# One block for a gated MLP and its experts: scatters spread between shared tiles, loops written out

## The chip, the cores and the metric

The kernel runs on one core of a Trainium2 chip. The metric is device time in microseconds (us); the median of several runs counts. A profile is one further execution, taken by the hardware profiler. Engines are TensorE (PE; its weight loads stand apart as PEld), VectorE (DVE), ScalarE (ACT), GpSimd (POOL) and SyncE (SP), which issues most transfers. "SPq" or "POOLq" in a row is the instruction queue of that engine.

## The reference

A tower of one layer over 4 x 1024 tokens of width 192, all in float32, batch in, batch out:

```
x  = token_table[ids] + segment_table[seg] + sinusoids        # embedding
x1 = x + attention(x)        # rms norm, 12 heads of 16, linear attention with decay and rotary angles
h  = x1 + gated_mlp(x1)      # rms norm, (silu(x w1) * (x w2)) w3, hidden width 512
s  = layer_norm(h) @ gate_w + gate_b                # 16 experts
out = h + expert_0(h) + sum over the 3 best of experts 1..15 of weight * expert_e(h)
expert_e(h) = layer_norm(gelu(h @ fc1[e])) @ fc2[e]           # 192 -> 384 -> 192
```

Expert 0 is shared: every token goes through it. The other fifteen are routed, three to a token, so 4096 x 3 rows have to be sorted by expert.

## The kernel before

The 4096 tokens are 32 tiles of 128. There are four stages, each a function with one block of instructions per engine. At the end of a block every engine drains and meets the others before the next block starts: `prepare` (embedding, folding of weights), `attend` (32 tiles), `ffn` (the gated MLP, the choice of experts and the sorting, in 8 groups of 4 tiles) and `experts`.

Each stage is a software pipeline of steps: step n handles stage 0 of tile n, stage 1 of tile n-1, and so on. `run_steps` writes the first turn and the last steps out straight and puts the steps between in a hardware loop (`Fori`) with register addresses; `all_steps` writes every step out. `attend` loops turns 1 to 7 of four tiles each; `ffn` loops turns 2 and 3 of two groups each; `experts` is written out already.

**Sorting.** A table in HBM, `x_rows`, has a region of rows for each expert. The region of expert 0 is filled in token order by plain transfers (L1339, on SP). For the routed experts VectorE works out a slot for each token and choice, and POOL sends the rows by indirect transfers of 128 rows each (L1376): 12 a group, 96 in all. `ffn` ends when all of them have landed.

**Experts.** There are 142 tiles of work: 8 shared ones (step 0 to 7), then 110 routed ones, then the other 24 shared ones. For a tile SP loads rows of `x_rows` with a transposing transfer (L1919, into `exT`); TensorE multiplies by the expert's first weights (L2059), ScalarE applies the gelu (L2116), VectorE takes statistics (L2320) and the low half of a split, TensorE transposes (L2092) and multiplies by the second weights (L2072). POOL makes the reciprocal root of the variance (`eva` L1976, `ers` L1984), VectorE or ScalarE scales, and for a routed tile POOL scatters the result to its tokens (`y_tok`, L1988).

Which rows and which expert a routed tile has is a table that the kernel works out itself, ahead of the first step: TensorE counts (L1998), VectorE makes numbers of tiles, places and padding (L2171 to L2197), TensorE turns the table (L2001, L2002), and VectorE packs it for the registers (L2203 to L2215). An expert's last tile is partly empty, so 128 zero rows are put behind every region: one plain transfer (L1950) and 15 indirect ones (L1952), all on POOL ahead of its first step. SP's first routed load waits for the table (`t_ok`) and for the zero rows (`t_padded`); ahead of it in SP's queue stand the eight shared loads and six transfers of bias rows (L1878).

A softmax of the scores is a chore of VectorE in steps 3, 4 and 9 to 11, with two exponentials on ScalarE in step 6, which need another function table than the gelu.

At the end the three expert outputs of a token are fetched, weighted and added (`merge`, L1961, L1964), and stored.

Of the kernel before, what the change touches and what calls it, by code (L numbers as in the profile page):

```python
# [39 lines left out]
P = 128  # L40
# [28 lines left out]
def done(i, n=1, k=0):  # L69

    return i * n + k + 1 + PRIME
# [88 lines left out]
def program(nc, x, seg, tok_table, seg_table, ln_w, w_comp, w_qkv, w_reso, qn_w, kn_w, w_outgate,  # L160
# [5 lines left out]
    with ExitStack() as top:  # L166
# [59 lines left out]
        ffn(nc, sbuf, sems, prime, bank, locals())  # L226
        experts(nc, sbuf, sems, prime, bank, locals())
# [653 lines left out]
def attend(nc, sbuf, sems, prime, bank, v):  # L881
# [4 lines left out]
    with ExitStack() as ctx:  # L886
# [42 lines left out]
        def pipeline(eng, step):  # L929
            run_steps(eng, step, NT, 4)  # L930
# [323 lines left out]
def ffn(nc, sbuf, sems, prime, bank, v):  # L1254
    v = named("Shared", v)
    NH = HID // P
    with ExitStack() as ctx:
# [14 lines left out]
        xp = sbuf(ctx, "xp", [P, 2, G, XW], F16)  # L1272
# [14 lines left out]
        slot_i = sbuf(ctx, "slot_i", [P, 2, G, TOPK], I32)  # L1287
# [23 lines left out]
        block = ctx.enter_context(nc.Block())  # L1311

        def pipeline(eng, step, last=2):
            run_steps(eng, step, NG, last, width=2)
# [28 lines left out]
        def _(pool):  # L1345
# [6 lines left out]
            def step(tile):  # L1352
# [16 lines left out]
                if tile(3):  # L1369

                    i, half, j = tile(3)
                    wait_alone(pool, s.f_int, done(i))
                    pool.wait_ge(s.f_lo, done(i))
                    for b in range(G):
                        for k in range(TOPK):
                            pool.indirect_dma_start(  # L1376
                                v.x_rows, bass.IndirectOffsetOnAxis(ap=slot_i[:, half, b, k:k + 1], axis=0),
                                xp[:, half, b, :], None).then_inc(f_send[half], 16)
# [366 lines left out]


def experts(nc, sbuf, sems, prime, bank, v):
    v = named("Shared", v)
    with ExitStack() as ctx:
# [10 lines left out]
        r_of = sbuf(ctx, "r_of", [1, TILES // 2, 2])  # L1760
        r_pack = sbuf(ctx, "r_pack", [1, TILES // 2], I32)
# [35 lines left out]
        stackT = sbuf(ctx, "stackT", [P, NT // 2, P], F16)  # L1797
# [3 lines left out]
        s = sems("t_cnt", "t_chain", "t_shared", "t_table", "t_turned", "t_ok", "t_all", "t_pad", "t_zero", "t_padded",  # L1801
# [15 lines left out]
        block = ctx.enter_context(nc.Block())  # L1817
# [3 lines left out]

        TURN_TO = LAST // W
# [44 lines left out]
        def _(sp):  # L1867
            prime(sp, *own["sp"])
            sp.wait_ge(s.t_shared, 1)
# [26 lines left out]

            def load_rows(pair):
# [9 lines left out]
            def step(tile):  # L1907
                if tile(0):
                    n, k, turn = tile(0)
                    if isinstance(n, int) and n == SHARED_FIRST:  # L1910
                        bias_rows()
                        sp.wait_ge(s.t_ok, 1)
                        sp.wait_ge(s.t_padded, E * 16)
                    if not (isinstance(n, int) and n >= LAST):
                        if tile.slot % 2 == 0:
                            load_rows(tile.turn * (W // 2) + tile.slot // 2)
                        if not (isinstance(n, int) and n < W):
                            wait_alone(sp, s.e_h, done(n) - W)
                        sp.dma_start(xT[:, k], v.x_rows[bass.ds(rows_at[tile.slot % 2], P), :],  # L1919
                                     transpose=True).then_inc(e_in[k], 16)  # L1920
# [21 lines left out]
        def _(pool):  # L1942
# [23 lines left out]
            def step(tile):  # L1966
                if tile(0):
# [28 lines left out]
        def _(pe):  # L1996
            prime(pe, *own["pe"])
            pe.matmul(SIDE[:, 256:256 + E], v.ones, v.chosen[:], start=True, stop=True).then_inc(s.t_cnt, 1)  # L1998
            pe.wait_ge(s.t_table, 1)
            for k in range(2):  # L2000
                mm = pe.matmul(SIDE[0:1, k * P:(k + 1) * P], table[:, k:k + 1], v.ident, start=True, stop=True)  # L2001
            pe.matmul(SIDE[:, 256:256 + P], table_e[:], v.ident, start=True, stop=True).then_inc(s.t_turned, 1)  # L2002
# [96 lines left out]
        def _(act):  # L2099
# [9 lines left out]
            def step(tile):  # L2109
# [24 lines left out]
                if tile.now == 6:  # L2134
# [14 lines left out]
        def _(dve):  # L2149
# [10 lines left out]
            def pack_rows(first, last):  # L2160
                two = slice(first // 2, last // 2)
                link(dve.scalar_tensor_tensor(r_pack[:, two], r_of[:, two, 1], 1024.0, r_of[:, two, 0], ALU.mult, ALU.add))

            link(dve.memset(e_row[:], 0.0))
            for at_tile, first, n in ((0, 0, SHARED_FIRST), (LAST, SHARED_FIRST, NT - SHARED_FIRST)):
                link(dve.tensor_copy(r_flat[:, at_tile:at_tile + n], v.rows[0:1, first:first + n]))
                pack_rows(at_tile, at_tile + n)
            dve.sem_inc(s.t_shared, 1)

            dve.wait_ge(s.t_cnt, 1)  # L2170
            link(dve.tensor_copy(count[:], SIDE[:, 256:256 + E]))  # L2171
            link(dve.scalar_tensor_tensor(pad_f[:], v.rows[:, 0:E], float(REGION), count[:], ALU.mult, ALU.add))
            link(dve.tensor_scalar(pad_f[:], pad_f[:], v.lpos[:, NG:NG + 1], None, ALU.add))
            dve.tensor_copy(pad_i[:], pad_f[:]).then_inc(s.t_pad, 1)

            link(dve.tensor_scalar(count_i[:], count[:], float(P - 1), None, ALU.add))
            link(dve.tensor_scalar(count_i[:], count_i[:], P.bit_length() - 1, None, ALU.logical_shift_right))
            link(dve.tensor_copy(tiles[:], count_i[:]))
            link(dve.memset(onesE[:], 1.0))
            link(dve.tensor_tensor_scan(ends[:], onesE[:], tiles[:], 0.0, ALU.mult, ALU.add))  # L2180


            i_col = v.lpos[:, NG:NG + 1]
            link(dve.tensor_scalar(past[:, 0, :], ends[:, 1:E], i_col, None, ALU.is_le))
            link(dve.tensor_tensor(past[:, 1, :], past[:, 0, :], tiles[:, 1:E], ALU.mult))
            link(dve.tensor_reduce(sums[:], past[:], AX.X, ALU.add))

            link(dve.tensor_scalar(used[:], ends[:, E - 1:E], i_col, None, ALU.is_gt))
            link(dve.tensor_scalar(sums[:, 0:1], sums[:, 0:1], used[:, 0:1], 1.0, ALU.mult, ALU.add))
            link(dve.tensor_scalar(sums[:, 1:2], sums[:, 1:2], i_col, used[:, 0:1], ALU.subtract, ALU.mult))  # L2190
            link(dve.tensor_scalar(sums[:, 1:2], sums[:, 1:2], -float(P), None, ALU.mult))
            link(dve.tensor_scalar(used[:], used[:], -float((E - 1) * REGION), float((E - 1) * REGION), ALU.mult, ALU.add))
            link(dve.tensor_tensor(sums[:, 1:2], sums[:, 1:2], used[:], ALU.add))
            link(dve.tensor_copy(table[:, 0:1], sums[:, 0:1]))
            link(dve.scalar_tensor_tensor(table[:, 1:2], sums[:, 0:1], float(REGION), sums[:, 1:2],
                                          ALU.mult, ALU.add))
            link(dve.tensor_copy(table_e[:], sums[:, 0:1].broadcast_to([P, P])))  # L2197
            dve.sem_inc(s.t_table, 1)
            dve.tensor_copy(b2s[:, 0, :], v.B2[:]).then_inc(s.c_b2, 1)
            dve.wait_ge(s.c_b2, 1)  # L2200
            dve.tensor_tensor(b2s[:, 1, :], v.B2[:], b2s[:, 0, :], ALU.subtract).then_inc(s.c_b2, 1)
            dve.wait_ge(s.t_turned, 1)
            link(dve.tensor_copy(e_row[:, W - 5 + SHARED_FIRST:W - 5 + LAST], SIDE[0:1, 0:RT]))  # L2203
            link(dve.memset(packs_f[:], 0.0))
            for j in reversed(range(5)):
                both = e_row[:, j + W - 8:j + W - 8 + TURNS * W].rearrange("p (q w) -> p q w", w=W)[:, :, 0:6:5]
                link(dve.scalar_tensor_tensor(packs_f[:], packs_f[:], 16.0, both, ALU.mult, ALU.add))
            link(dve.tensor_copy(packs[:], packs_f[:]))
            link(dve.tensor_scalar(r_flat[:, SHARED_FIRST:LAST], SIDE[0:1, P:P + RT], 1.0 / P, None, ALU.mult))
            pack_rows(SHARED_FIRST, LAST)  # L2210
            dve.sem_inc(s.t_ok, 1)
            link(dve.tensor_copy(e_all[:, SHARED_FIRST:LAST], SIDE[:, 256:256 + RT]))
            dve.sem_inc(s.t_all, 1)
            link(dve.tensor_scalar(spills[:], v.rows[:, 0:TILES], float(P), 1.0 + TOPK * NB * L, ALU.mult, ALU.add))
# [189 lines left out]
```

## Time and profile before

| | us |
|---|---|
| median of 3 runs | 1057.88 (1057.08 to 1059.85) |
| profiled execution, its time | 1060.04 |
| its span, first to last instruction | 1058.3 |
| TensorE busy in the span | 820.9 (78%) |
| VectorE busy | 745.2 (70%) |
| POOL busy | 692.9 (65%) |
| ScalarE busy | 585.0 (55%) |

Busy time is the time in which an engine executes; register, branch, semaphore and transfer-issuing instructions don't count, except POOL's indirect transfers, which do. The granted clock is a share of TensorE's full speed. A timeline row gives the start, the length, and in brackets how long the engine had been idle and what ended that.

### The profile page before, as it was taken

What the parts mean: (1) busy time and instruction counts of PE and PEld (TensorE: products, weight loads), DVE (VectorE), ACT (ScalarE), POOL (GpSimd) and SP (SyncE); (2) the same over time, 40 slices, a digit from 0 to 9 for tenths busy, and PEclk for the clock granted to TensorE, in tenths of its full rate; (3) what the DMA queues carried; (4) which work ended last, traced back from release to release, by engine and by line L of the source; (5) the groups of instructions that cost most, each with busy time, mean ns of one, the idle gap of its engine ahead of it and who ended that gap; (6) DMA issues with size and microseconds to landing.
All of it is one profiled execution on the core that took longest, in us unless ns stands there. A gap on an engine that the chain in (4) does not pass through costs nothing. (4 is left out here: it accounts for less than half of the span.)

```text
span 1058.3 us, 26288 instructions
## 1 busy us (share of the span) xinstructions
PE 820.9 (78%) x7323; PEld 584.0 (55%) x7323; DVE 745.2 (70%) x2386; ACT 585.0 (55%) x1327; POOL 692.9 (65%) x944
## 2 busy tenths in 40 slices
PE   2898458888888888579978840479999999999761
PEld 1465337676667777435555530256666666666541
DVE  4599748888888888356777850467877776767872
ACT  2588624444444444265665420257777777777872
POOL 5788056777777777201677675637777777778795
PEclk9999759999999999679999975689999999999996
DMA  6971000000000000010232232325454555541672
GB/s 131 263 197 28 2 1 2 1 0 0 0 0 0 0 0 1 18 29 21 104 112 101 83 134 85 116 61 99 111 108 116 113 112 117 113 108 43 198 212 74
DMA packets 129403, 79.68 MB, mean 75 GB/s; under 512 B 87387, under 2 KB 122807, under 8 KB 129303
## 3 DMA queue, kind: packets, MB, share of 16 engines
q1 hardware_dynamic: 116186, 49.74, 19.2%
q0 software_dynamic: 12256, 28.66, 9.7%
q8 instruction: 47, 0.77, 0.3%
q14 instruction: 54, 0.43, 0.2%
q10 hardware_dynamic: 860, 0.08, 0.1%
HBM read 26.92 MB, written 32.83 MB: 56 GB/s over the span
## 5 line engine op out<-in xcount | busy, mean ns | idle before, releaser
L2072 PE MATMUL bank<-W,hT 128*128 (+1 forms) x1278 | 133.8, 250 | 32.6 <-ACT hT L2124 13.5
L2072 PEld LDWEIGHTS bank<-W,hT 128*128 128x128 f16 x1278 | 99.2, 98 | 79.8 <-issue 40.5
L2320 DVE BATCH_NORM_STATS2 est<-h 128x6 f32<-128x384 f32 x142 | 79.3, 558 | 81.7 <-ACT h L2116 81.0
L974 POOL TENSOR_TENSOR rn<-ms,neghalf 128x24 f32<-128x24 f32 x32 | 133.3, 4167 | 3.3 <-POOL ms L971 1.2
L1988 POOL DMA_INDIRECT y_tok<-y,dest_i x110 | 120.4, 1095 | 21.6 <-issue 21.6
L2059 PE MATMUL bank<-W,exT 128*128 (+1 forms) x590 | 119.9, 335 | 7.1 <-issue 4.0
L1376 POOL DMA_INDIRECT x_rows<-xp,slot_i x96 | 95.5, 995 | 34.7 <-issue 27.6
L2116 ACT ACTIVATE h<-bank 128x384 f32<-128x384 f32 x142 | 69.3, 488 | 50.6 <-PE bank L2059 49.5
L2124 ACT ACTIVATE hT<-bank 128x384 f16<-128x384 f16 x142 | 69.3, 488 | 41.1 <-PE bank L2092 33.7
L1495 PE MATMUL bank<-xnT,w 96*128 96x512 f16 x384 | 88.2, 389 | 2.0 <-ACT xnT L1468 2.0
L1984 POOL TENSOR_TENSOR ers<-eva,neghalf 128x1 f32<-128x1 f32 x142 | 81.3, 572 | 12.1 <-POOL eva L1976 0.5
L2322 DVE SCALAR_TENSOR_TENSOR hp<-h,hp 128x384 f16<-128x384 f32 x142 | 81.7, 576 | 0.0
L2059 PEld LDWEIGHTS bank<-W,exT 128*128 128x128 f16 x590 | 53.2, 99 | 44.3 <-issue 23.6
L2119 ACT ACTIVATE hp<-h 128x384 f16<-128x384 f32 x142 | 74.3, 523 | 4.5
L2092 PE MATMUL bank<-ident,hp 128*128 128x128 f16 x852 | 71.9, 221 | 1.9 <-DVE hp L2322 1.9
L1150 DVE TENSOR_TENSOR att<-bank,mats 128x384 f32<-128x384 f32 x128 | 65.2, 551 | 2.3 <-PE bank L1056 1.7
L1056 PE MATMUL bank<-qkT 16*128 16x128 f32 x768 | 60.7, 289 | 5.9 <-issue 2.8
L1495 PEld LDWEIGHTS bank<-xnT,w 96*128 96x128 f16 x384 | 38.2, 101 | 46.5 <-issue 4.0
L1976 POOL TENSOR_SCALAR eva<-emv 128x1 f32<-128x1 f32 x142 | 28.0, 197 | 53.3 <-DVE emv L2334 42.4
L1056 PEld LDWEIGHTS bank<-qkT 16*128 16x128 f32 x768 | 48.6, 188 | 20.1 <-issue 18.7
L2092 PEld LDWEIGHTS bank<-ident,hp 128*128 128x128 f16 x852 | 54.9, 99 | 4.5 <-DVE hp L2322 2.3
L1045 PE MATMUL bank<-wlat,latT 128*128 128x384 f16 x192 | 39.0, 343 | 19.1 <-issue 10.9
(326 smaller groups left out, 1985.5 us busy)
## 6 DMA issues: line engine op xcount, KB each, us to landing
x1buf<-y_tok SPq DMA_DIRECT2D x32, 288.0 KB, 3.6
x_rows<-xp SPq DMA_DIRECT2D x8, 512.0 KB, 3.0
W<-in_L_ffn_fc_w SPq DMA_DIRECT2D x14, 288.0 KB, 6.6
out<-hbuf SPq DMA_DIRECT2D x32, 96.0 KB, 2.2
W<-in_L_ffn_fc_w SPq DMA_DIRECT2D x14, 192.0 KB, 4.6
W<-in_L_ffn_fc_w SPq DMA_DIRECT2D x28, 96.0 KB, 4.9
exT<-x_rows SPq DMA_TRANSPOSE x118
y_tok<-y,dest_i POOLq DMA_INDIRECT x110
```

Of the source, the lines that this page charges most:

```text
L974: pool.tensor_tensor(rn[:], ms[:], v.neghalf[:, 0:NQ], ALU.pow).then_inc(s.a_rn, 1)
L1056: mm = pe.matmul((S0, S1)[jj][:, g * P:(g + 1) * P], qkT[r, 1, g * P:(g + 1) * P], qkT[r, 0, g * P:(g + 1) * P], start=True, stop=True)
L1376: pool.indirect_dma_start(v.x_rows, bass.IndirectOffsetOnAxis(ap=slot_i[:, half, b, k:k + 1], axis=0), xp[:, half, b, :], None).then_inc(f ...
L1495: mm = pe.matmul(dst[:], w12[:, a, q, cols], xnT[:, c, q, :], start=(m == 0 and q == 0), stop=(m == 2 and q == 1))
L1984: pool.tensor_tensor(rs[:, k:k + 1], va[:, k:k + 1], v.neghalf[:, 0:1], ALU.pow).then_inc(s.e_rs, 1)
L1988: pool.indirect_dma_start(v.y_tok, bass.IndirectOffsetOnAxis(ap=dest_i[:, k:k + 1], axis=0), y[:, k % 4, :], None).then_inc(e_out[k % 4], 16)
L2059: mm = pe.matmul(HP[m][:, 0:FH], rows_of(n, k)[0:rows, c, :], w[0:rows, b, :], start=(j == 0), stop=(j == len(PACKED) - 1))
L2072: mm = pe.matmul(YP[m][:, 0:D], hT[:, m, a, c * P:(c + 1) * P], w[:, b, c, :], start=(j == 0 and c == 0), stop=(j == 2 and c == FK - 1))
L2092: mm = pe.transpose(half_bank(dst, FH)[:, c * P:(c + 1) * P], hp[:, m, a, c * P:(c + 1) * P], v.ident16[:])
L2119: act.activation(hp[:, m, 0, :], h[:, m, :], ACT.Copy, scale=HS).then_inc(s.e_hi, 1)
L2320: dve.bn_stats(st[:, m, :], h[:, m, :]).then_inc(s.e_st, 1)
L2322: dve.scalar_tensor_tensor(hp[:, m, 1, :], h[:, m, :], HS, hp[:, m, 0, :], ALU.mult, ALU.subtract).then_inc(s.e_lo, 1)
```

## The change

`ffn` and `experts` now share one block: no draining and meeting between them, and one at the end for both. Waits on single semaphores take that place. The buffers `xp` and `slot_i` of the scatters outlive `ffn`.

- The 12 scatters of the last group move from `ffn` into the first six steps of `experts` on POOL, two ahead of each step's `eva` and `ers`. The wait for all scatters moves to SP, ahead of its first routed load.
- The zero rows move from POOL's indirect transfers to SP: 16 plain transfers, 15 of them with a row number loaded into a register, between the shared loads and the bias rows.
- VectorE's work on the table is cut into portions: the counts ahead of step 0, then one portion at the end of each of the steps 0 to 4 and 6. TensorE turns the table at the start of step 6. The softmax chores move from steps 3 and 4 to 7 and 8, the exponentials from step 6 to 8.
- Shared loads have fixed addresses; rows of the table are loaded for routed tiles only.
- The loops of `attend` and `ffn` are written out (`all_steps`); SP's own loop in `ffn` stays.

```
-        ffn(nc, sbuf, sems, prime, bank, locals())
-        experts(nc, sbuf, sems, prime, bank, locals())
+        xp = sbuf(top, "xp", [P, 2, G, XW], F16)
+        slot_i = sbuf(top, "slot_i", [P, 2, G, TOPK], I32)
+        with nc.Block() as block:
+            sent = ffn(nc, sbuf, sems, prime, bank, locals())
+            experts(nc, sbuf, sems, prime, bank, locals())
...
         def pipeline(eng, step):
-            run_steps(eng, step, NT, 4)
+            all_steps(step, NT, 4, 4)
...
         def pipeline(eng, step, last=2):
-            run_steps(eng, step, NG, last, width=2)
+            all_steps(step, NG, last, 2)
...
+        def send_row(pool, half, b, k):
+            pool.indirect_dma_start(
+                v.x_rows, bass.IndirectOffsetOnAxis(ap=slot_i[:, half, b, k:k + 1], axis=0),
+                xp[:, half, b, :], None).then_inc(f_send[half], 16)
...
-                    for b in range(G):
-                        for k in range(TOPK):
-                            pool.indirect_dma_start(
...
+                    if i < NG - 1:
+                        for b in range(G):
+                            for k in range(TOPK):
+                                send_row(pool, half, b, k)
...
-            for send in f_send:
-                pool.wait_ge(send, (NG // 2 * NS + 1) * 16)
...
+            def pad_regions():
+                sp.wait_ge(s.t_pad, 1)
+                sp.wait_ge(s.t_zero, 1)
+                sp.dma_start(v.x_rows[E * REGION:, :], zero[:]).then_inc(s.t_padded, 16)
+                for first in range(1, E, 5):
+                    _, starts = nc.values_load_multi_w_load_instructions(
+                        pad_i[0:1, first:first + 5], engines=[mybir.EngineType.SP], min_val=0,
...
+                    for row in starts:
+                        sp.dma_start(v.x_rows[bass.ds(row, P), :], zero[:]).then_inc(s.t_padded, 16)
...
-                    if isinstance(n, int) and n == SHARED_FIRST:
+                    if n == SHARED_FIRST:
+                        pad_regions()
                         bias_rows()
                         sp.wait_ge(s.t_ok, 1)
                         sp.wait_ge(s.t_padded, E * 16)
...
+                        for send in v.sent.send:
+                            sp.wait_ge(send, v.sent.rows)
+                    if n < SHARED_FIRST:
+                        sp.dma_start(xT[:, k], v.x_rows[n * P:(n + 1) * P, :], transpose=True).then_inc(e_in[k], 16)
...
-            pool.wait_ge(s.t_pad, 1)
-            pool.wait_ge(s.t_zero, 1)
-            pool.dma_start(v.x_rows[E * REGION:, :], zero[:]).then_inc(s.t_padded, 16)
-            for e in range(1, E):
-                pool.indirect_dma_start(v.x_rows, bass.IndirectOffsetOnAxis(ap=pad_i[:, e:e + 1], axis=0),
-                                        zero[:], None).then_inc(s.t_padded, 16)
+            still = [(b, k) for b in range(G) for k in range(TOPK)]
...
             def step(tile):
+                for b, k in still[2 * tile.now:2 * tile.now + 2]:
+                    v.sent.send_row(pool, 1, b, k)
...
+            pe.wait_ge(v.sent.kept, v.sent.all_kept)
+            pe.wait_ge(v.sent.place, v.sent.placed)
             pe.matmul(SIDE[:, 256:256 + E], v.ones, v.chosen[:], start=True, stop=True).then_inc(s.t_cnt, 1)
...
             def step(tile):
+                if tile.now == TABLE_AT:
+                    turn_table()
...
-                if tile.now == 6:
+                if tile.now == 8:
...
-            chores = {3: soft_less, 4: soft_scores, 9: soft_sums, 10: soft_taken, 11: soft_scaled, 12: stack_hi,
+            chores = {0: tile_ends, 1: tiles_past, 2: tile_places, 3: tile_table, 4: tile_spills, 6: tile_numbers,
+                      7: soft_less, 8: soft_scores, 9: soft_sums, 10: soft_taken, 11: soft_scaled, 12: stack_hi,
                       13: stack_lo, 14: stack_again}
```

## Rows read from the trace of the kernel before

**Rows 1.** Busy by stretch: length; PE, PEld, DVE, ACT, POOL; clock, DMA share, GB/s.

```profile
640.00:673.40 33.40, 2.07 (x8) 1.37 (x9) 5.27 (x28) 1.28 (x1) 16.52 (x20) 0.50 0.22 72
...
698.40:968.00 269.60, 251.81 (x2363) 175.11 (x2361) 194.16 (x746) 204.22 (x448) 198.49 (x327) 0.99 0.48 104
```

**Rows 2.** Timeline of POOL at the seam: start us, us, engine, line, operation.

```profile
624.76 1.08 POOL L1376 DMA_INDIRECT x_rows<-xp,slot_i  x1 [0.47 <-issue]
...
654.14 0.96 POOL L1376 DMA_INDIRECT x_rows<-xp,slot_i  x1 [0.30 <-issue]
...
687.23 0.96 POOL L1952 DMA_INDIRECT x_rows<-zero,pad_i  x1 [0.30 <-issue]
...
688.52 0.58 POOL L1984 TENSOR_TENSOR ers<-eva,neghalf 128x1 f32<-128x1 f32 x1
```

**Rows 3.** Timeline of TensorE at the seam.

```profile
636.79 0.64 PE L1527 MATMUL bank<-mask,mats 128*128 128x64 f32 x2
...
673.44 2.98 PE L2059 MATMUL bank<-W,exT 128*128 128x384 f16 x10
...
698.39 0.22 PE L2050 MATMUL bank<-ident,exT 128*128 128x128 f16 x1
```

**Rows 4.** POOL's DRAIN at four block ends, by source line: ns, start us.

```profile
L242 POOLq DRAIN  x1: 3770/3770/3770, 104.8 to 104.8; - x1
...
L886 POOLq DRAIN  x1: 692/692/692, 444.7 to 444.7; - x1
...
L1257 POOLq DRAIN  x1: 8068/8068/8068, 656.8 to 656.8; - x1
...
L1749 POOLq DRAIN  x1: 9700/9700/9700, 1047.2 to 1047.2; - x1
```

**Rows 5.** Timeline of POOL in the attention loop.

```profile
235.76 4.17 POOL L974 TENSOR_TENSOR rn<-ms,neghalf 128x24 f32<-128x24 f32 x1
...
245.22 4.17 POOL L974 TENSOR_TENSOR rn<-ms,neghalf 128x24 f32<-128x24 f32 x1 [0.17 <-POOL ms L971]
...
271.78 4.17 POOL L974 TENSOR_TENSOR rn<-ms,neghalf 128x24 f32<-128x24 f32 x1
```

**Rows 6.** Timeline of TensorE in the gated MLP, one group a step.

```profile
490.39 1.09 PE L1485 MATMUL bank<-ident,xn 128*96 128x128 f16 x16 [0.87 <-DVE xn L1618]
...
509.98 1.09 PE L1485 MATMUL bank<-ident,xn 128*96 128x128 f16 x16 [0.93 <-DVE xn L1618]
...
593.10 1.09 PE L1485 MATMUL bank<-ident,xn 128*96 128x128 f16 x16 [1.12 <-DVE xn L1618]
```

**Rows 7.** Timeline of SP's queue at the seam.

```profile
609.87 18.74 SPq L1339 DMA_DIRECT2D x_rows<-xp  x2
...
668.01 12.79 SPq L1919 DMA_TRANSPOSE exT<-x_rows  x8
...
690.26 24.79 SPq L1919 DMA_TRANSPOSE exT<-x_rows  x12
```

**Rows 8.** SP's queue: a wait (us), two source lines (ns minimum/median/maximum).

```profile
SPq L1342 <- DMA x_rows<-xp: 2.8, 1, 2.8
...
L1878 SPq DMA_DIRECT2D B2s<-b2s x6: 582/591/1571, 680.9 to 685.1; - x6
...
L1899 SPq TENSOR_LOAD <-r_pack x59: 262/269/714, 667.3 to 944.9; - x59
```

**Rows 9.** Timeline of VectorE, the last straight steps of the attention.

```profile
158.09 0.17 DVE L1241 TENSOR_TENSOR den<-bank,scale 128x12 f32<-128x12 f32 x1 [0.63 <-PE bank L1133]
...
166.89 0.17 DVE L1241 TENSOR_TENSOR den<-bank,scale 128x12 f32<-128x12 f32 x1 [0.63 <-PE bank L1133]
```

**Rows 10.** Timeline of POOL, operations ahead of two DRAINs.

```profile
104.72 1.18 POOL L434 TENSOR_TENSOR p<-m2e,neghalf 128x4 f32<-128x4 f32 x1
...
1047.21 0.59 POOL L1964 TENSOR_TENSOR hbuf<-hbuf,x1buf 128x192 f32<-128x192 f32 x1
```

**Rows 11.** POOL's output scatters by source line.

```profile
L1988 POOL DMA_INDIRECT y_tok<-y,dest_i x110: 1058/1058/1445, 717.5 to 977.4; - x110
```

More of the change, by code:

```diff
@@ L1997, in _, with turn_table @@
             prime(pe, *own["pe"])
+            pe.wait_ge(v.sent.kept, v.sent.all_kept)
+            pe.wait_ge(v.sent.place, v.sent.placed)
             pe.matmul(SIDE[:, 256:256 + E], v.ones, v.chosen[:], start=True, stop=True).then_inc(s.t_cnt, 1)
[L1999 to L2002, printed above, removed]
+            def turn_table():
+                pe.wait_ge(s.t_table, 1)
+                for k in range(2):
+                    pe.matmul(SIDE[0:1, k * P:(k + 1) * P], table[:, k:k + 1], v.ident, start=True, stop=True)
+                pe.matmul(SIDE[:, 256:256 + P], table_e[:], v.ident, start=True, stop=True).then_inc(s.t_turned, 1)
             experts_of = {}
@@ L2158, in _ @@
             r_flat = r_of[:].rearrange("p n k -> p (n k)")
[L2160 to L2176, printed above, removed]
@@ L2186, in _ @@
[L2186 to L2199, printed above, removed]
@@ L2200, in _ @@
[L2200 to L2214, printed above, removed]
-            link(dve.tensor_scalar(spills[:], spills[:], v.lpos[:, NG:NG + 1], None, ALU.add))
+            i_col = v.lpos[:, NG:NG + 1]
@@ new lines, in counts, with tile_ends @@
+            def counts():
+                dve.wait_ge(s.t_cnt, 1)
+                link(dve.tensor_copy(count[:], SIDE[:, 256:256 + E]))
+                link(dve.scalar_tensor_tensor(pad_f[:], v.rows[:, 0:E], float(REGION), count[:], ALU.mult, ALU.add))
+                dve.tensor_copy(pad_i[:], pad_f[:]).then_inc(s.t_pad, 1)
+            def tile_ends():
+                link(dve.tensor_scalar(count_i[:], count[:], float(P - 1), None, ALU.add))
+                link(dve.tensor_scalar(count_i[:], count_i[:], P.bit_length() - 1, None, ALU.logical_shift_right))
+                link(dve.tensor_copy(tiles[:], count_i[:]))
+                link(dve.memset(onesE[:], 1.0))
+                link(dve.tensor_tensor_scan(ends[:], onesE[:], tiles[:], 0.0, ALU.mult, ALU.add))
@@ new lines, in tiles_past, with tile_places @@
+            def tiles_past():
+                link(dve.tensor_scalar(past[:, 0, :], ends[:, 1:E], i_col, None, ALU.is_le))
+                link(dve.tensor_tensor(past[:, 1, :], past[:, 0, :], tiles[:, 1:E], ALU.mult))
+                link(dve.tensor_reduce(sums[:], past[:], AX.X, ALU.add))
+                link(dve.tensor_scalar(used[:], ends[:, E - 1:E], i_col, None, ALU.is_gt))
+                link(dve.tensor_scalar(sums[:, 0:1], sums[:, 0:1], used[:, 0:1], 1.0, ALU.mult, ALU.add))
+            def tile_places():
+                link(dve.tensor_scalar(sums[:, 1:2], sums[:, 1:2], i_col, used[:, 0:1], ALU.subtract, ALU.mult))
+                link(dve.tensor_scalar(sums[:, 1:2], sums[:, 1:2], -float(P), None, ALU.mult))
+                link(dve.tensor_scalar(used[:], used[:], -float((E - 1) * REGION), float((E - 1) * REGION),
+                                       ALU.mult, ALU.add))
+                link(dve.tensor_tensor(sums[:, 1:2], sums[:, 1:2], used[:], ALU.add))
+                link(dve.tensor_copy(table[:, 0:1], sums[:, 0:1]))
@@ L2217, in merge @@
+            counts()
             def merge(t):
```

61 lines of the change are left out of this document (39 added, 22 removed).

## Prediction

> **What bounds the kernel now.** I read the busy time by stretch first, to see which stage leaves the engines empty. Between 640.00 and 673.40 us TensorE works 2.07 of 33.40 us at a granted clock of 0.50, the lower of its two levels (1.2 GHz); from 698.40 to 968.00 us it works 251.81 of 269.60 us at 0.99 [rows 1]. So the routed tiles are bound by TensorE, and the seam ahead of them, between the gated MLP and the experts, is bound by nothing that computes.
>
> Then the timelines of the seam, engine by engine. GpSimd (POOL) issues the sorting scatters of the last two groups back to back, from 624.76 us to 654.14 + 0.96 = 655.1 us, 24 of them; then come the 15 zero-row scatters, the last at 687.23 us, and only then the first `ers` of the experts, at 688.52 us [rows 2]. TensorE has its last matmul of the MLP at 636.79 us, its first expert matmul at 673.44 us and its first routed tile at 698.39 us [rows 3].
>
> Between scatters and experts stands the end of a block. Its POOL entry is a DRAIN of 8.07 us, begun at 656.8 us; the other engines wait for it until 665 us. I listed that instruction at all four block ends: 3.77, 0.69, 8.07 and 9.70 us [rows 4]. At the end of the kernel it runs from 1047.2 to 1056.9 us, behind everything else, so its length is on the path there.
>
> Last, the loops to be unrolled. In the attention the POOL instruction `rn` marks one tile each: 235.76, 245.22 and, four tiles after the first, 271.78 us [rows 5]. In the MLP one transposing matmul group marks a step [rows 6].
>
> **The change part by part.**
>
> *One block, scatters between shared tiles.* After the change TensorE can count and start the shared tiles once its MLP is done. What is late next is the first routed tile, so I follow what that waits for.
>
> SyncE (SP): the last x rows are issued at 609.87 + 18.74 = 628.6 us [rows 7] and land 2.8 us later [rows 8]: 631.4. Eight shared loads took 12.79 us, 1.6 each [rows 7]: 644.2, ahead of the shared tiles, which start near 639. SP is then the queue that the zero rows are moved to: 16 plain transfers ahead of the bias rows. Not one of this kind with a register address is in the trace. The nearest row is the bias transfer: 0.58 / 0.59 / 1.57 us; I take 0.59 + 0.05 between two, 16 x 0.64 = 10.2 us. The lower end is the same transfers wholly hidden under POOL (0), the upper a load with a register address, 1.6 us: 25.6. The register loads are 15 at 0.27 us (0.26 to 0.71) [rows 8]: 4.0 (to 10.7). The six bias transfers then need 5 x 0.59 + 1.57, 4.7 us with the gaps. Sum: 644.2 + 10.2 + 4.0 + 4.7 = 663.1 us.
>
> POOL: the group before last ends near 640 (12 x 1.26 us after 624.76). Then some 1.5 us of memsets (an estimate: three short fills), and two scatters ahead of each of six tiles. A scatter keeps 0.96 + 0.30 us [rows 2]; 12 are 15.1 us, and five tiles' `eva` and `ers` (0.58 and a shorter one ahead of it, 0.9 with gaps) are 4.5. The last is issued by 661.2 us, begun at 660; the one begun at 654.14 was waited for before the DRAIN of 656.8 [rows 4], 2.7 us: landed at about 662.6. Queued behind each pair of scatters are `eva` and `ers` of a tile; VectorE's output step waits for them, and TensorE's second product two tiles later for that. A step is then about 3.4 us, TensorE reaches step 8 near 655 and waits there for the first routed load.
>
> Both queues come out near 663. From SP's first routed load (690.26) to TensorE's first use (698.39) [rows 3, 7] lie 8.1 us, in which TensorE was itself late; I take 3 us for a load to land, near the 2.8 above. First routed tile at 666.5 instead of 698.4: **32 us less**. With the upper ends on SP (25.6 + 10.7 + 4.7 after 644.2, landing 3) it is 688, 10 us less; with POOL alone, 665.6, 33.
>
> *The table in portions.* Of VectorE's small steps 28 are its 5.27 us of work in the seam [rows 1]; the rest followed within some 4 us (an estimate: the same number of short steps again). They now lie in steps 0 to 6 beside tiles that go at POOL's pace; the last portion ends near 656, before SP needs it. Nothing is added unless POOL's cover is gone; then it is up to 3 us. The softmax steps moved from 3, 4 and 6 to 7, 8 and 8 bring the same work to the head of the routed tiles; it stood at nearly the same time before. Nothing.
>
> *Unrolled loops.* An attention iteration is 271.78 - 235.76 = 36.02 us; the tile at the jump takes 9.46, so the other three average 8.85 [rows 5]. The jump is 0.61 us; seven are 4.3. The one step with all but one stage that is already straight takes 166.89 - 158.09 = 8.80 [rows 9], which would make it 7 x (36.02 - 35.20) = 5.7; the lower end is nothing beyond half of the jump, 2. In the MLP a straight step takes 509.98 - 490.39 = 19.59 us, the next four 83.12 / 4 = 20.78 [rows 6]: 4 x 1.19 = 4.8. Part of that may belong to POOL's scatters, which begin in the straight step; with half of it the gain is 2.4. I take 4.5 + 4.0 = **8.5 us less** (4.4 to 10.5).
>
> *What comes back at the end.* The DRAIN lengths follow the number of POOL's DMAs since the DRAIN before. None: 0.69, of which most is the last addition still running. 32 gathers: begun at 104.8 while an operation ran to 104.72 + 1.18 = 105.9 [rows 10], so 3.77 - 1.1 = 2.7, or 83 ns each. 98 in the MLP: 8.07, 82 ns each. 126 in the experts (110 outputs, 15 zero scatters, one plain): 9.70 less the 0.6 of the last addition [rows 10], 72 ns each [rows 4]. By the code's own waits all of those DMAs had landed when it began, so it is a cost per DMA, not a wait for data. With one block there is one DRAIN for 98 + 110 = 208: 15.0 to 17.2 us where 9.1 stands. Nothing hides it. **6.5 us more**; bounds 0 (only the last stretch counts, or it has a ceiling at what was seen) and 8.1.
>
> One rule of the Trainium skill speaks against putting scatters beside tiles, and the row first: 110 output scatters beside a busy VectorE took 1.06 / 1.06 / 1.45 us, 0.96 when alone [rows 2, 11]. At worst 12 x (1.45 - 0.96) = 5.8 us. The skill's page "SBUF — State Buffer", section "Who interferes with whom", says a VectorE operation in a two-port mode holds the port pair that GpSimd writes descriptors through, and the DMA then stands still. By that rule the 12 scatters cost the 5.8 us, not nothing, and the sum would be 1030.
>
> **Sum.** 32 + 8.5 - 6.5 = 34 us less. The profiled execution has a span of 1058.3 and a time of 1060.04 us; the median of the runs is 1057.88, near the span. 1057.9 - 34 = **1024 us**.
>
> **The rivals.**
> (a) *The DRAIN does not add up.* For: 72 ns each at 126 against 82 at 98, so it may level off. Against: three points close to one line. Then 1024 - 6.5 = 1017.5.
> (b) *SP becomes the bound at the seam.* Zero rows at 1.2 to 1.6 us each and slow register loads: 9 to 22 us later. For: a stray bias transfer of 1.57; against: its median of 0.59 [rows 8]. Time 1033 to 1046.
> (c) *Scatters slowed by VectorE*: 12 at up to 1.45 us beside its work [rows 11], 5.8 us on POOL's queue ahead of the first routed load. For: output scatters never take less than 1.06 beside it; against: their median is no more than that. 1030.
> (d) *Unrolling gives nothing*: steps are bound by the chain, not by the jump. For: only one tile in four is long. Against: the two straight steps. 1032.5.
> (e) *The other side: straight code comes too slowly to TensorE's queue in the attention.* 28 tiles there and 4 MLP steps lose the loop. With 32 - 6.5 = 25.5 us gained elsewhere it decides from 25.5 / 32 = 0.8 us a step; at 1.2 us it gives 1058 + 13 = 1071. Against: the experts are straight code already and keep TensorE busy 93% of the time [rows 1].
>
> **How the numbers follow.** Forecast 0.50, (a) 0.17, (b) 0.13, (c) 0.09, (d) 0.07, (e) 0.04. The range 1012 to 1042 takes in (a), (c), (d), most of (b), and the bounds of the unrolling; it leaves out about 0.15. About 0.3% (3 us) is what a measurement of this kernel can tell from no change; only (e) lies past it, and no case within it: faster 0.95, same 0.01 for what I overlook, slower 0.04.
>
> **What would show it.** After: no DRAIN between MLP and experts; TensorE's first expert matmul within 3 us of its last MLP matmul; first routed tile some 30 us after that; `rn` at an even 8.8 to 8.9 us; MLP steps near 19.8; one DRAIN of 15 us or more at the end; routed stretch as long as before, 270 us. I am wrong if SP's zero rows end after 670, if the final DRAIN stays near 9.7, or if the routed stretch changes.

## The result, and the profile after

The changed kernel takes **1017.88 us** (median of 4 runs, 1016.59 to 1022.09) against 1058.87 us before in the same session: a ratio of 0.9611 with a 95% interval of 0.959 to 0.9632, 41 us less. The forecast was 1024 us with a range of 1012 to 1042. The time lies inside it, but 6 us below the forecast, where rival (a) stood (1017.5).

The profiled execution after has a span of 1014.8 us (time 1016.75), the one before 1058.3. I cut both spans at the same five instructions:

| stretch | before | after | difference | forecast |
|---|---|---|---|---|
| start to the first `rn` of the attention | 137.28 | 134.96 | -2.3 | 0 |
| first to last `rn` | 278.62 | 273.89 | -4.7 | -4.5 |
| to TensorE's last matmul of the MLP | 220.89 | 216.35 | -4.5 | -4.0 |
| to TensorE's first routed tile | 61.60 | 29.45 | -32.15 | -32 |
| to POOL's last addition | 348.82 | 349.03 | +0.2 | 0 |
| to the end | 11.09 | 11.12 | 0.0 | +6.5 |

The last row is the miss. The first has nothing of the change in it. The changed kernel and the nine kernels of the experiments that have no spare transfers ahead of it reach this `rn` at 134.9 to 135.7 us, and of before there is one trace only: whether its 2.3 us are chance is not shown. Without that row the rows add up to 41.2 us; the medians differ by 41.0.

The seam on TensorE, in the timeline of after (start, length, engine, line, operation), answers to [rows 3]:

```profile
625.20 0.63 PE L1528 MATMUL bank<-mask,mats 128*128 128x64 f32 x2
...
626.24 0.58 PE L2016 MATMUL bank<-chosen,mats 128*128 128x16 f32 x2 [0.41 <-DVE rank L1680]
...
626.66 3.35 PE L2082 MATMUL bank<-W,exT 128*128 128x384 f16 x10
...
654.65 0.29 PE L2073 MATMUL bank<-ident,exT 128*128 128x128 f16 x1 [7.51 <-DMA exT<-x_rows]
```

TensorE's count matmul (L2016) starts 0.41 us after the MLP's last matmul (L1528) has ended. The first product of a shared tile (L2082) starts 1.46 us after the MLP's last has started; before, 36.65 us lay between these two. The first routed tile follows 29.45 us after the MLP's last; TensorE waited 7.51 us for its load. Why the load came then is seen in SP's queue, which answers to [rows 7], and in POOL's timeline, which answers to [rows 2]:

```profile
620.51 10.61 SPq L1934 DMA_TRANSPOSE exT<-x_rows  x8
...
631.23 0.51 SPq L1905 DMA_DIRECT2D x_rows<-zero  x1
...
633.59 11.00 SPq L1911 DMA_DIRECT2D x_rows<-zero  x15
...
644.69 3.75 SPq L1882 DMA_DIRECT2D B2s<-b2s  x6
...
651.96 20.43 SPq L1939 DMA_TRANSPOSE exT<-x_rows  x12
```

```profile
613.18 1.08 POOL L1315 DMA_INDIRECT x_rows<-xp,slot_i  x1 [0.47 <-issue]
...
627.44 0.96 POOL L1315 DMA_INDIRECT x_rows<-xp,slot_i  x1 [0.31 <-DVE slot_i L1690]
...
628.39 0.54 POOL L1964 MEMSET zero<- 128x512 f16 x1
...
648.90 0.96 POOL L1315 DMA_INDIRECT x_rows<-xp,slot_i  x1 [0.30 <-issue]
...
659.26 0.47 POOL L1992 TENSOR_SCALAR eva<-emv 128x1 f32<-128x1 f32 x1 [7.58 <-DVE emv L2361]
```

SP has its zero rows and bias rows out by 644.69 + 3.75 = 648.4 and issues the first routed load at 651.96. SP's waits name what it stood on (us in all, times, longest):

```profile
SPq L1932 <- DMA x_rows<-xp,slot_i: 2.8, 1, 2.8
```

So POOL's last scatter (issued at 648.90) and its landing end the seam: SP stood there for 2.8 us, to 651.3, and the register loads of the first routed tile take the rest. VectorE has the table ready 0.4 us before SP comes free; the row that completes it, in VectorE's timeline, is

```profile
647.83 0.17 DVE L2236 CAST packs<-packs_f 1x38 int32<-1x38 f32 x1
```

The attention and the MLP, by the same marks as [rows 5, 6] (POOL's `rn`, TensorE's transposes of one group):

```profile
223.91 4.17 POOL L977 TENSOR_TENSOR rn<-ms,neghalf 128x24 f32<-128x24 f32 x1
...
232.71 4.17 POOL L977 TENSOR_TENSOR rn<-ms,neghalf 128x24 f32<-128x24 f32 x1
```

```profile
501.77 1.09 PE L1486 MATMUL bank<-ident,xn 128*96 128x128 f16 x16 [0.92 <-DVE xn L1619]
...
521.76 1.09 PE L1486 MATMUL bank<-ident,xn 128*96 128x128 f16 x16 [0.93 <-DVE xn L1619]
```

Every attention tile takes 8.8 us now, also the one that took 9.46 at the jump; an MLP step takes 19.99. The routed tiles, by busy time as in [rows 1], are what they were:

```profile
655.00:925.00 270.00, 252.65 (x2362) 175.88 (x2361) 194.25 (x744) 204.43 (x445) 202.53 (x326) 0.99 0.49 105
```

252.65 of 270 us on TensorE (251.81 of 269.6 before), at a granted clock of 0.99. And the DRAINs of POOL, which answer to [rows 4]; there are three block ends left:

```profile
L245 POOLq DRAIN  x1: 3760/3760/3760, 102.2 to 102.2; - x1
...
L889 POOLq DRAIN  x1: 689/689/689, 436.8 to 436.8; - x1
...
L228 POOLq DRAIN  x1: 9699/9699/9699, 1003.6 to 1003.6; - x1
```

The last one has 208 DMAs of POOL behind it where the one of before had 126, and takes 9.699 us where that took 9.700.

### The profile page after: what moved, and what is told of

Its sections match the earlier page's. It is cut to its first block and busy times, and to the rows that moved or that the text cites. A ratio compares the mean times of both kernels' runs of the same rounds, so it can differ in the third digit from the quotient of the medians.

```text
span 1014.8 us, 25383 instructions
## 1 busy us (share of the span) xinstructions
PE 820.1 (81%) x7323; PEld 585.3 (58%) x7323; DVE 741.5 (73%) x2381; ACT 585.6 (58%) x1327; POOL 682.9 (67%) x928
## 5 line engine op out<-in xcount | busy, mean ns | idle before, releaser
L2095 PE MATMUL bank<-W,hT 128*128 (+1 forms) x1278 | 134.9, 251 | 27.6 <-ACT hT L2147 11.0
L2082 PE MATMUL bank<-W,exT 128*128 (+1 forms) x590 | 120.4, 336 | 7.1 <-issue 4.0
L2000 POOL TENSOR_TENSOR ers<-eva,neghalf 128x1 f32<-128x1 f32 x142 | 83.3, 586 | 11.9 <-POOL eva L1992 0.2
L2082 PEld LDWEIGHTS bank<-W,exT 128*128 128x128 f16 x590 | 53.5, 99 | 44.2 <-issue 23.8
L1992 POOL TENSOR_SCALAR eva<-emv 128x1 f32<-128x1 f32 x142 | 31.2, 220 | 48.0 <-DVE emv L2361 38.6
```

The costliest lines, as they stand in the source:

```text
L2000: pool.tensor_tensor(rs[:, k:k + 1], va[:, k:k + 1], v.neghalf[:, 0:1], ALU.pow).then_inc(s.e_rs, 1)
L2082: mm = pe.matmul(HP[m][:, 0:FH], rows_of(n, k)[0:rows, c, :], w[0:rows, b, :], start=(j == 0), stop=(j == len(PACKED) - 1))
L2095: mm = pe.matmul(YP[m][:, 0:D], hT[:, m, a, c * P:(c + 1) * P], w[:, b, c, :], start=(j == 0 and c == 0), stop=(j == 2 and c == FK - 1))
```

## The experiments

Edits of the changed kernel are written against it, the first against the kernel before. Distances at the seam are counted from TensorE's last matmul of the MLP, or from the count matmul of L2016 that follows it by 1.04 us, so that a shift of the whole trace drops out.

### The unrolled loops alone

```diff
 def pipeline(eng, step):            # attention, before
-    run_steps(eng, step, NT, 4)
+    all_steps(step, NT, 4, 4)
 def pipeline(eng, step, last=2):    # gated MLP, before
-    run_steps(eng, step, NG, last, width=2)
+    all_steps(step, NG, last, 2)
```

> The kernel before with the attention and MLP loops written out, and nothing else of the change. Forecast's terms: attention tiles at an even 8.8 us (4.5 us less), MLP steps of 20.0 instead of 20.8 us (4.0 less), so 1058.9 - 8.5 = 1050 us. Rival (d): the steps are bound by their chains and not by the jump, the rn marks keep their period of 36.0 us over four tiles, 1058 to 1059. A third: the attention's 4.5 us are kept, and the MLP's are lost behind it, because the sorting scatters end at a pace of their own and set the seam, 1054.

Measured: 1048.11 us against 1059.12, ratio 0.9893 (0.9863 to 0.9922), 11 us less. TensorE's seam:

```profile
626.93 0.64 PE L1543 MATMUL bank<-mask,mats 128*128 128x64 f32 x2
...
688.53 0.22 PE L2066 MATMUL bank<-ident,exT 128*128 128x128 f16 x1
```

The seam is 688.53 - 626.93 = 61.60 us, to the hundredth what it was before: what the loops give is kept behind them, and the third possibility falls, like rival (d). By the trace the attention gives 3.4 us here and the MLP 4.1, 7.5 in all; the rest of the difference (2.4 ahead of the attention, 1.7 behind the seam) is not in stretches that this edit touches. The forecast of 8.5 us lies inside the interval, close to its edge.

### The zero rows back on POOL

```diff
 # SP, ahead of the bias rows
-    pad_regions()
 # POOL, at step 6
+    if tile.now == 6:
+        pool.wait_ge(s.t_pad, 1)
+        pool.wait_ge(s.t_zero, 1)
+        pool.dma_start(v.x_rows[E * REGION:, :], zero[:]).then_inc(s.t_padded, 16)
+        for e in range(1, E):
+            pool.indirect_dma_start(v.x_rows, ... pad_i[:, e:e + 1] ..., zero[:], None).then_inc(s.t_padded, 16)
 # VectorE, ahead of pad_i: an indirect transfer needs a row number for each partition
+    link(dve.tensor_scalar(pad_f[:], pad_f[:], i_col, None, ALU.add))
```

> The changed kernel, but the 15 zero regions and the plain fill go out from POOL again, behind the twelve sorting scatters, and not from SP. If POOL's queue is what ends the seam (its last scatter landed at about 651.9, SP was free at 648.4), 15 x 1.26 + 0.9 = 19.8 us come on top: first routed tile near 674 instead of 654.7, time 1017.9 + 20 = 1038 us. If SP's own queue or the table had been the bound, the zero rows would leave SP sooner and the loss would stay under 10 us, 1020 to 1027. If the last DRAIN counted every DMA, it would be 223 x 0.082 = 18 us; with a ceiling it stays 9.7.

Measured: 1036.27 us, ratio 0.9779 (0.975 to 0.9808), 18 us above the changed kernel. POOL's zero rows, and two output scatters that are spoken of below:

```profile
650.88 0.67 POOL L1985 DMA_DIRECT2D x_rows<-zero  x1
...
669.66 0.96 POOL L1987 DMA_INDIRECT x_rows<-zero,pad_i  x1 [0.30 <-issue]
...
699.07 1.06 POOL L2010 DMA_INDIRECT y_tok<-y,dest_i  x1 [1.79 <-ACT y L2162]
...
925.90 1.06 POOL L2010 DMA_INDIRECT y_tok<-y,dest_i  x1 [0.42 <-issue]
```

```profile
675.60 0.29 PE L2079 MATMUL bank<-ident,exT 128*128 128x128 f16 x1 [28.26 <-DMA exT<-x_rows]
```

The 16 DMAs keep POOL from 650.88 to 670.62, 19.7 us, and the first routed tile moves from 654.65 to 675.60. POOL's queue ends the seam, and moving the zero rows to SP is worth 18 of the 41 us. The DRAIN at the end has 224 DMAs behind it:

```profile
L228 POOLq DRAIN  x1: 9699/9699/9699, 1023.5 to 1023.5; - x1
```

### All twelve scatters ahead of the shared tiles

```diff
-    for b, k in still[2 * tile.now:2 * tile.now + 2]:
+    for b, k in still[12 * tile.now:12 * tile.now + 12]:
```

> The changed kernel with all twelve of the last group's scatters ahead of the shared tiles' steps and not two by two between them. The last lands near 647 instead of 651.9, so SP could load the first routed tile at its own 648.4. But the shared tiles' eva and ers then wait to about 645, and at 2.4 to 3 us a tile the eight are done near 660: first routed tile 5 us later than the 654.7 of the changed kernel, 1023 us. If the shared tiles' products don't wait for ers, it is 3 us earlier, 1015.

Measured: 1023.76 us, ratio 0.9658 (0.9639 to 0.9677), 6 us above the changed kernel, as the first reading said. SP, TensorE and VectorE at the seam:

```profile
644.46 3.75 SPq L1882 DMA_DIRECT2D B2s<-b2s  x6
...
657.71 12.50 SPq L1939 DMA_TRANSPOSE exT<-x_rows  x7
```

```profile
647.38 1.60 PE L2095 MATMUL bank<-W,hT 128*128 128x192 f16 x9 [6.95 <-DVE hT L2355]
...
660.42 0.29 PE L2073 MATMUL bank<-ident,exT 128*128 128x128 f16 x1 [4.25 <-DMA exT<-x_rows]
```

```profile
656.87 0.17 DVE L2236 CAST packs<-packs_f 1x38 int32<-1x38 f32 x1
```

TensorE stands 6.95 us in the middle of the shared tiles: their `ers` wait behind the scatters, and VectorE, whose `hT` it needs, waits 8.2 us for an `ers`. With the tiles the portions of the table are late: the row that completes it moves from 647.83 to 656.87, and SP, free at 648.2, waits 8.8 us for VectorE and issues the first routed load only at 657.71. So the two by two order is worth 6 us, because it keeps the table in time.

### What the DRAIN's length follows

Five kernels ask this. One more DRAIN in the middle of the output scatters, and spare DMAs ahead of the attention, whose own DRAIN has nothing behind it otherwise:

```diff
 # drain_mid: behind the 55th of the 110 output scatters
+    if n - SHARED_FIRST == 54:
+        pool.drain()
 # spare_160: ahead of the attention's tiles, all waited for
+    for u in range(160):
+        pool.dma_start(v.y_tok[u * P:(u + 1) * P, 0:32], state[:, 0, 0, :]).then_inc(s.a_spare, 16)
+    pool.wait_ge(s.a_spare, 160 * 16)
```

> The changed kernel with one more DRAIN on POOL, behind the 55th of the 110 output scatters; 153 DMAs of POOL lie between the DRAIN before it (end of the attention) and it. Prediction's theory (0.082 us for every DMA since the last DRAIN, no ceiling): 12.6 us there and 55 x 0.083 + 0.6 = 5.1 us at the end. Ceiling (what 110 cost, about 9.1 us, is the most): 9.1 there, 5.1 at the end. Only the last stretch counts (output scatters alone): 4.5 there, 5.1 at the end. Time: 4.6 us saved at the end; a stop of 4.5 us in the routed tiles is mostly hidden (1014), one of 9 us costs about as much as is saved (1017).

> The changed kernel with 160 spare plain DMAs on POOL ahead of the attention's tiles (128 rows of 128 B each into a tensor that is written again later), all landed 300 us before that block ends. Its time is 100 to 250 us longer and says nothing; the DRAIN at the end of the attention, 0.69 us with no DMAs, is what is asked. Adds up without ceiling: 160 x 0.082 + 0.6 = 13.7 us. Ceiling: 9 to 9.8. Only DMAs still under way or of the last stretch count: 0.7.

Measured, in one run each: drain_mid 1020.16 us (span 1018.3), spare_160 1109.33. The DRAINs of drain_mid, and POOL around the added one:

```profile
L2007 POOLq DRAIN  x1: 7407/7407/7407, 807.0 to 807.0; - x1
...
L228 POOLq DRAIN  x1: 5191/5191/5191, 1011.6 to 1011.6; - x1
```

```profile
807.75 1.06 POOL L2004 DMA_INDIRECT y_tok<-y,dest_i  x1 [0.20 <-issue]
...
814.54 0.19 POOL L1992 TENSOR_SCALAR eva<-emv 128x1 f32<-128x1 f32 x1 [5.73 <-issue]
```

The spare DMAs on POOL, and the DRAIN 300 us later:

```profile
130.05 60.07 POOL L946 DMA_DIRECT2D y_tok<-state  x113
...
192.93 24.91 POOL L946 DMA_DIRECT2D y_tok<-state  x47 [2.81 <-issue]
```

```profile
L889 POOLq DRAIN  x1: 4535/4535/4535, 525.9 to 525.9; - x1
```

The DRAIN at the end of drain_mid has 55 scatters behind it and takes 5.19 - 0.6 = 4.6 us: 83 ns each. The one in the middle holds POOL for 814.54 - 808.81 = 5.7 us, not the 9.1 of a ceiling and not the 12.6 of all 153: it is what 55 cost (4.5) and 1.1 more. The ceiling as I had put it falls. And of 160 spare DMAs the DRAIN counts (4.535 - 0.689) / 0.0825 = 47. POOL itself shows where the rest went: after 113 of them it stands still for 2.81 us, and 160 - 113 = 47. The stop in the middle was not hidden either: the output scatters, from first to last, took 265.1 us instead of 259.7, and the time was lost that the end had gained.

Next I took it that a row of like DMAs counts, and that one of another shape ends it:

```diff
 # odd_last (behind the 110th output scatter), odd_one (behind the 55th)
+    if n - SHARED_FIRST == 109:
+        pool.dma_start(v.scratch, zero[:]).then_inc(s.t_odd, 16)
 # odd_one: 60 spare DMAs of 128 B a row, then 40 of 64 B; drain_first: 100 of 128 B, and
+    if n == SHARED_FIRST:
+        pool.drain()          # ahead of the first output scatter
```

> The changed kernel with one more DMA on POOL behind the last output scatter: a plain one of another shape (zeros into a spare tensor). Three DRAINs of 9.70 us behind 126, 207 and 223 DMAs and one of 5.19 behind 55 fit 0.083 us for each of the last row of like DMAs. If a DMA of another shape ends that row, the DRAIN at the end falls to some 0.7 us and the time to 1017.9 - 9 = 1009 us. If it is the number of output scatters, whatever comes between, the DRAIN stays at 9.7 to 9.8 and the time at 1018.

> The changed kernel with the same odd DMA behind the 55th output scatter, and 100 spare plain DMAs ahead of the attention, 60 of 128 B a row and then 40 of 64 B. Row of like DMAs: 55 x 0.083 + 0.6 = 5.2 us at the end. Count of output scatters: 9.7. At the end of the attention: 40 x 0.083 + 0.6 = 3.9 us if a change of shape ends the row, 8.9 if all 100 count in full, 3.0 if plain ones cost 0.024 each (160 of them made 4.54).

> The changed kernel with a DRAIN just ahead of the first output scatter, 98 DMAs of POOL and some 25 us of little work behind it, and 100 spare plain DMAs of one shape ahead of the attention. If the scatters of the sorting stay on the account until a DMA of another shape comes, 98 x 0.083 = 8.1 us there; if POOL works them off while it waits, under 0.7. At the end 110 x 0.083 + 0.6 = 9.7 by both. At the end of the attention 3.0 us (0.024 each) or 8.9 (0.083 each).

Measured: odd_last 1018.24 us, ratio 0.9612 (0.9581 to 0.9642), no change; odd_one 1080.31 and drain_first 1086.96 (one run each), both with 100 spare DMAs in them. The DRAINs of the three, in this order:

```profile
L229 POOLq DRAIN  x1: 9627/9627/9627, 1004.2 to 1004.2; - x1
```

```profile
L890 POOLq DRAIN  x1: 8868/8868/8868, 491.2 to 491.2; - x1
...
L229 POOLq DRAIN  x1: 9621/9621/9621, 1067.2 to 1067.2; - x1
```

```profile
L2009 POOLq DRAIN  x1: 8674/8674/8674, 737.7 to 737.7; - x1
...
L228 POOLq DRAIN  x1: 9676/9676/9676, 1073.8 to 1073.8; - x1
```

The theory of like rows falls: an odd DMA shortens nothing, and 100 spare DMAs of two shapes cost (8.868 - 0.683) / 100 = 82 ns each. The sorting scatters are also not worked off while POOL waits: just ahead of the first output scatter 98 still cost 8.67 - 0.55 of the `ers` before it = 8.1 us.

I call the DMAs that the next DRAIN would count its account. The 98 must then go off it between the first output scatter and the last, and POOL's timeline of the changed kernel has one place that can be it, ahead of the 18th output scatter:

```profile
718.36 1.06 POOL L2004 DMA_INDIRECT y_tok<-y,dest_i  x1 [2.06 <-ACT y L2156]
...
720.52 1.06 POOL L2004 DMA_INDIRECT y_tok<-y,dest_i  x1 [0.20 <-issue]
```

The usual 0.2 us is 2.06 there. The row names ACT's `y`, but that had ended at 715.35 and the last operation of POOL at 716.31. With 98 + 17 DMAs since the last DRAIN it is the 116th. Two of the 98 carry a single row of 64 B (L1354); leave them out, and 113 lie ahead of the stop. The other traces have the same number. In the trace of before, where a DRAIN has just cleared the sorting scatters, a short stop of 0.42 us stands behind 16 zero rows and 97 output scatters; in spare_160 one stands behind 113 spare DMAs.

With the zero rows on POOL there are two stops. The first, 1.79 us, stands ahead of the second output scatter, behind 96 + 16 + 1 = 113. The second, 0.42 us, stands ahead of the 98th, behind 16 + 97 = 113 if the first has taken the sorting scatters off and left the zero rows. In drain_first, where a DRAIN just ahead of the output scatters has cleared the account, no such stop stands ahead of any of the 109 behind the first.

What stays for the last DRAIN of all these kernels is what the output scatters alone make: 110 x 0.0825 = 9.1 us, and 0.6 for the last addition. So **82.5 ns for each DMA on the account, and with 113 on it a stop at which older ones go off** fits all the lengths shown here. That 98, 16 and 113 go off, and not also the 17 output scatters that had landed, is read from these lengths and counts; why, no run shows.

### A shorter last DRAIN, and an earlier last scatter

```diff
 # drain_often
+    if n == SHARED_FIRST:
+        pool.drain()          # ahead of the first routed tile's eva
+    if n > SHARED_FIRST and (n - SHARED_FIRST) % 5 == 0:
+        pool.drain()          # ahead of the scatter
 # three_a_step
-    pool.memset(B2s[:], 0.0) ...; pool.memset(stack[:, :, 3, :], 0.0) ...      # moved behind step 3's scatters
-    for b, k in still[2 * tile.now:2 * tile.now + 2]:
+    for b, k in still[3 * tile.now:3 * tile.now + 3]:
```

> The changed kernel with a DRAIN on POOL in the stop ahead of the first routed tile (98 DMAs on the account: 98 x 0.0825 = 8.1 us, where POOL waits 7.6 us anyway) and one ahead of every fifth output scatter (5 x 0.0825 = 0.41 us each, 21 of them). The one at the end then has five DMAs left: 1.0 instead of 9.7 us. POOL's room in the routed tiles decides what is left of it: if the 0.4 us are taken up by its idle time, 1009 to 1010 us; if POOL has no room (a stop of 5.7 us in the middle made the routed stretch 5.6 us longer), 21 x 0.41 = 8.7 us come back and it is 1018.

> The changed kernel with the last twelve scatters three by three ahead of the shared tiles' steps 0 to 3, and two of POOL's three fills behind them. The last scatter begins some 2.7 us earlier (two eva/ers pairs of 0.97 and 0.8 of fills less) and lands near 649.2 instead of 651.9, just behind SP's last bias row (648.4) and the table (647.8). If POOL ends the seam, the first routed tile and the end come 2.7 us earlier, 1015 us. If the table or the shared tiles are pushed back by it as with all twelve first, no gain or a loss, 1018 to 1021.

> The two together: 1018 less 8 and less 2.7 is 1007 us if POOL has room for the short DRAINs, 1015 if it has none.

Measured: drain_often 1031.92 us, ratio 0.9747 (0.9707 to 0.9786); three_a_step 1018.36, 0.9626 (0.9593 to 0.9658); both 1031.05, 0.9731 (0.9705 to 0.9757). The DRAINs of drain_often:

```profile
L2007 POOLq DRAIN  x21: 1258/1801/2989, 687.4 to 945.5; - x21
...
L228 POOLq DRAIN  x1: 1102/1102/1102, 1024.5 to 1024.5; - x1
```

The one at the end is 8.6 us shorter, as said, and the time is 14 us longer: the 21 short ones take 1.8 us in the median, of which up to 0.57 is the `ers` before. From the end of that `ers` to the scatter 1.2 to 3.1 us pass, 1.9 in the median, instead of 0.19: 1.7 us more, not 0.41. So a DRAIN there costs some 1.3 us beside its count (1.1 in drain_mid), and POOL has no room for it in the routed tiles: from the first output scatter to the last it is 281.6 us instead of 259.7. Whether that is the landing of the last scatter is not told apart.

In three_a_step POOL's and SP's timelines show the exchange of one wait for another:

```profile
647.32 0.96 POOL L1315 DMA_INDIRECT x_rows<-xp,slot_i  x1 [0.30 <-issue]
...
648.28 0.43 POOL L1982 MEMSET B2s<- 128x384 f16 x1
```

```profile
648.79 3.75 SPq L1882 DMA_DIRECT2D B2s<-b2s  x6
...
653.31 16.98 SPq L1939 DMA_TRANSPOSE exT<-x_rows  x10
```

POOL's last scatter starts 2.8 us earlier, counted from the count matmul, but the fill of the bias tile now stands behind it, SP's bias rows wait for that until 648.79, and the first routed load comes no earlier. The last kernel mends this:

```diff
 # three_a_step_2, against three_a_step: the fill of B2s is ahead of the scatters again; SP:
-    if n == SHARED_FIRST:
-        bias_rows()
+    if n == W + 4:            # behind the first four routed loads
+        bias_rows()
```

> As three_a_step, but with the fill of the bias tile ahead of the scatters again and SP's six bias rows moved behind the first four routed loads, so that neither queue waits for the other: in three_a_step POOL was done 2.8 us earlier, counted from TensorE's first expert matmul, but SP's bias rows waited for the fill that had been moved, and the first routed load came no earlier. Now POOL's last scatter (2.4 us earlier than in the changed kernel) should be what ends the seam: first routed tile 26.0 us after the first expert matmul instead of 28.4, time 1015.5 us. If something else ends it (the table at 647.8, or the shared tiles), the distance stays above 27.5 and the time at 1017 to 1018.

Measured: 1018.38 us (six runs, 1014.32 to 1021.31), ratio 0.9605 (0.9582 to 0.9628). TensorE:

```profile
626.48 0.58 PE L2018 MATMUL bank<-chosen,mats 128*128 128x16 f32 x2 [0.41 <-DVE rank L1680]
...
652.81 0.29 PE L2075 MATMUL bank<-ident,exT 128*128 128x128 f16 x1 [5.51 <-DMA exT<-x_rows]
```

The distance from the count matmul to the first routed tile falls to 26.33 us from 28.41, near the 26.0 expected; in the times these 2 us can't be told from nothing, as its interval and that of the changed kernel overlap almost wholly. No version here is shown to be faster than the changed kernel.

## Why the prediction was right, and where it was wrong

**The seam (32 us): right, and by its own steps.** From the MLP's last matmul the forecast had SP ready after 26.3 us, POOL's scatters landed after 25.8 and the routed tile after 29.7. Measured: SP 23.2, the scatters landed 26.1, the first load 26.8, the tile 29.45. SP's terms were each a little large: eight shared loads 10.6 instead of 12.8 us (1.33 each), zero rows and register loads 13.5 instead of 14.2, bias rows 3.75 instead of 4.7. So the two queues did not come out together; POOL was last, 2.8 us behind SP. That SP's excess did not move the sum is owed to POOL's terms, which were right. Undoing the zero rows' move shows the same from the other side, and rival (b) is out.

**The scatters beside tiles: nothing, rightly.** The twelve took 12.5 us in all in the timeline, 1.04 each, 0.9 us over 0.96 each, not the 5.8 of rival (c). The rows behind that rival were misread: 0.96 and 1.06 go with the place on POOL, beside the same work of VectorE. Of the twelve, the five right behind an `ers` take 1.06 to 1.17 us, and five of the six right behind another scatter take 0.96. With all twelve in a row (scatters_first) they take 11.9 us. The Trainium skill's page "SBUF — State Buffer", section "Who interferes with whom", has VectorE's two-port operations hold back the descriptors that GpSimd writes. No run here tests that; at most these 0.9 us can be its share.

**The table in portions: 0, right, with less cover than I gave it.** I had its last portion 7 us ahead of SP's need; it was 4.1 ahead of the first load (647.83 to 651.96), and 0.4 ahead of SP's coming free. With all scatters first the cover is gone and the table alone sets the first routed load.

**The unrolled loops (8.5 us): right.** 4.7 and 4.5 in the changed kernel, 3.4 and 4.1 alone. A tile is 8.8 us, as the straight step had been; MLP steps are 19.99, between the 19.59 of the straight one and the 20.78 of the loop, so only a part of that difference was the loop's, as allowed for; that the rest belongs to POOL's scatters is not shown. (d) and (e) are out.

**The DRAIN at the end (+6.5 us): wrong, and it is the whole miss.** The step that failed is "with one block there is one DRAIN for 98 + 110 = 208". Its price per DMA was right (82 ns measured, 72 to 83 assumed), and so was the reading that DMAs count which have been waited for: 98 still stood there just before the first output scatter. What failed is the adding up: on the way the older ones go off, in a stop of 2 us on POOL, and 110 are left, with 208 DMAs as with 126, so that the DRAIN took 9.70 us and not 15 or more. The sign was in my own rows: 9.1 us over 126 gave 72 ns where the other two gave 82 and 83. I read it as a lower price; it was a smaller number, 110. Rival (a) had the time, at 0.17, and half of the reason: the price per DMA does not level off, the number does. "Only the last stretch counts" was my lower bound; in effect it was the case.

Where the stop of 2 us went: the stretch from the first routed tile to the last addition is 349.03 against 348.82 us, so it does not show at the end; what took it up is not shown.

## What to carry to other kernels

A seam between two stages is costed queue by queue, with every DMA issue that is moved past it; the last of the queues sets the gain, and work taken off that one (here POOL's 16 zero rows, 19.7 us on its queue and 18 in the time) is worth nearly its full length, as long as the queue that takes it has room. When a price per item comes out uneven over three points, doubt the number of items before the price. A gain on one queue counts only up to the next queue's end: 2.8 us on POOL moved the first routed load not at all, and 2 us of it showed at the seam only when the fill was back ahead of the scatters and the bias rows stood behind the first loads.

## What the runs showed of the hardware that was not expected

- POOL's DRAIN takes 82.5 ns for each of POOL's DMAs since the last DRAIN, as long as no stop as below lies between, also 300 us after they have landed and been waited for; plain and indirect ones, of 64 B or 1 KB a row, cost the same (100 spare ones 8.2 us, 98 scatters 8.1, 55 scatters 4.6).
- With 113 of them on the account (two that carry a single row left out) POOL stops ahead of the next one: 0.2 us longer than usual where 16 went off, 1.6 to 1.9 us where 98 did, and for 2.8 us behind 113 plain ones back to back. Behind the stop the next DRAIN no longer counts those.
- A DRAIN of five DMAs in the middle of the routed tiles held POOL for about 1.7 us, not 0.41; 21 of them made the kernel 14 us slower although the last one became 8.6 us shorter.
- A plain transfer with a register address took SP about 0.73 us from one to the next (15 in 11.0 us, the register loads between them included), where 0.64 and another 0.27 for each register load were assumed.
